# Rotary attention: batch two's queries and keys made inside batch one's main loop, with head means folded into the weights and gamma, beta and rotation folded into tables

## The edit

Batch one's queries and keys are made ahead of its main loop as before, by a new pipeline. Batch two's are made in steps 91 to 127 of batch one's main loop, a tile every three steps, and in steps 127 to 136 twenty of batch two's maxes run, two a step; its lead then has 17. Both batches' norms run first. The query and key weights have each head's mean subtracted once, on VectorE, while they are turned, so that projected queries and keys have mean zero. Gamma is multiplied into the cosine and sine tables and beta's share becomes a third table (`plus`), all made once on GpSimd; rotation reads the projection straight from PSUM. In batch two the deviation's inverse comes from GpSimd and the transposed queries and keys are copied by VectorE; in batch one ScalarE does both (with VectorE's reciprocal). The heads' groups are taken in reverse order, and the places for keys, queries and values grow so that batch two's can stand beside batch one's.

```diff
+    R = 3
+    PSTEPS = T + 4
+    EVERY = 3
+    LEAD = MU + AHEAD
...
+    FIRST = MAXES - LEAD
+    EARLY = FIRST + EVERY * PSTEPS
+    def next_batch(st, late):
+        s_, r = divmod(st - late - FIRST, EVERY)
+        return s_ if r == 0 and 0 <= s_ < PSTEPS else None
+    def early_maxes(i, st):
+        return [2 * (st - EARLY) + j for j in range(2)] if i == 0 and EARLY <= st < LAST + 1 else []
...
         @block.gpsimd
...
+            for n, to in ((0, by_cos), (1, plus)):
+                for j in range(2):
+                    pool.tensor_tensor(to[:, :, j, :], cos[:], gb[:, n, j, :].unsqueeze(1).to_broadcast([P, T, HD]), ALU.mult)
...
+            pool.tensor_tensor(plus[:], plus[:], plus2[:], ALU.add).then_inc(table, 1)
...
+            for t in range(T):
+                pool.wait_ge(m["sum2_done"], T + t + 1)
...
+                pool.tensor_scalar(hrs[:, t % 2, :], hsum[:, t % 2, :], HD * WS * WS * E3, None, ALU.add).then_inc(veps, 1)
...
+                pool.tensor_tensor(hrs[:, t % 2, :], hrs[:, t % 2, :], mhalf[:], ALU.pow).then_inc(m["hrs_done"], 1)
...
         @block.scalar
...
+            def rounded(i, t):
...
+                for to, at, step in ((qa[:, t], 0, 2), (ka[:, t % 2], H, 1)):
+                    ins = act.activation(to[:, :, 0:step + 1:step, :], qk[:, t % R, at:at + H, :].unsqueeze(2).to_broadcast([P, H, 2, HD]), ACT.Copy)
+                ins.then_inc(m["hi_done"], 1)
+            def squares(i, t):
...
+                act.activation(work[:, t % 2], got[:, 0, :].rearrange("p (h f) -> p h f", h=HK), ACT.Square).then_inc(m["sq_done"], 1)
...
+                    if i == 0:
+                        p = next_batch(st, 0)
+                        if p is not None and 0 <= p - 3 < T:
+                            rounded(1, p - 3)
+                        p = next_batch(st, 2)
+                        if p is not None and p < T:
+                            squares(1, p)
...
         @block.vector
...
+            def centre(n):
...
+                dve.tensor_reduce(wmean[:, n % 2, :], got, AX.X, ALU.add).then_inc(cen1, 1)
...
+            def turned_norm(i, t):
...
+                dve.tensor_reduce(hsum[:, t % 2, :], work[:, t % 2], AX.X, ALU.add).then_inc(m["sum2_done"], 1)
...
+                for n in range(2):
+                    to, frm = slice(n * half, (n + 1) * half), slice((1 - n) * half, (2 - n) * half)
+                    ins = dve.tensor_tensor(rot4[:, :, :, to], got[:, :, :, frm],
+                                            by_sin[:, t, :, to].unsqueeze(2).to_broadcast([P, 2, H, half]), ALU.mult)
...
+                dve.tensor_tensor(q4, got, by_cos[:, t].unsqueeze(2).to_broadcast([P, 2, H, HD]), ALU.mult).then_inc(m["c_done"], 1)
...
+                dve.tensor_tensor(q, q, rot[:], ALU.add).then_inc(m["add_done"], 1)
+            def scale(i, t):
...
+                if i == 0:
+                    dve.wait_ge(m["hdev_done"], t + 1)
+                    dve.reciprocal(hrs[:, t % 2, :], hsum[:, t % 2, :]).then_inc(m["hrs_done"], 1)
...
+                dve.tensor_tensor(q, q, hrs[:, t % 2, :].unsqueeze(2).to_broadcast([P, HK, HD]), ALU.mult).then_inc(m["scaled"], 1)
...
+                dve.tensor_tensor(q4, q4, plus[:, t].unsqueeze(2).to_broadcast([P, 2, H, HD]), ALU.add).then_inc(m["rope_done"], 1)
...
+                    if i == 0:
+                        p = next_batch(st, 0)
+                        if p is not None:
+                            if 0 <= p - 1 < T:
+                                turned_norm(1, p - 1)
+                            if 0 <= p - 2 < T:
+                                scale(1, p - 2)
+                            if 0 <= p - 3 < T:
+                                low_parts(1, p - 3)
+                            if 0 <= p - 4 < T:
...
+                                copy_turned(dve, 1, p - 4)
+                    for u in early_maxes(i, st):
+                        query_max(1, u)
...
         @block.tensor
...
+                    if i == 0:
+                        p = next_batch(st, 0)
+                        if p is not None and 0 <= p - 4 < T:
+                            turn_qk(1, p - 4)
+                        p = next_batch(st, 2)
+                        if p is not None and p < T:
+                            if p == 0:
+                                pe.wait_ge(m["xlo_done"], 2)
+                            qkv(1, p)
+                    for u in early_maxes(i, st):
...
+                        max_scores(1, u)
```

More of the change, by code:

```diff
@@ L598, in rotary_attention, with quad, pair_place, head_place @@
     NS = 3
+    R = 3
+    PSTEPS = T + 4
+    EVERY = 3
+    LEAD = MU + AHEAD
+    def quad(d):
+        return QUADS - 1 - d
+    def pair_place(i, p):
+        return p + 2 * i
+    def head_place(i, h):
+        return h + 8 * i
     def av_step(q):
@@ L618, in turn_steps, with main_uses @@
         return (QSTEPS * d - AHEAD + 1, QSTEPS * d - AHEAD + 2)
[L620 to L624, removed]
+    LAST = y_step(OUTS - 1)
+    FIRST = MAXES - LEAD
[5 more added lines that the diff above has]
+        return [2 * (st - EARLY) + j for j in range(2)] if i == 0 and EARLY <= st < LAST + 1 else []
+    MAXES_EARLY = 2 * (LAST + 1 - EARLY)
+    def main_uses(i, st):
+        if LEAD + st < MAXES:
+            yield "max", i, LEAD + st
         for d in range(1, QUADS):
@@ L627, in rotary_attention, with lead_uses, take @@
                 if st == turn_steps(d)[j]:
-                    ORDER.append(("turn", 2 * d + j))
-        for n in range(QUADS * QH):
+                    yield "turn", i, 2 * d + j
+        for n in range(OUTS):
             if st == out_step(n):
-                ORDER.append(("out", n))
-            if n >= (QUADS - 1) * QH:
+                yield "out", i, n
+            if n >= OUTS - QH:
                 if st == x_step(n):
-                    ORDER.append(("x", n % QH))
+                    yield "x", i, n % QH
                 if st == y_step(n):
-                    ORDER.append(("y", n % QH))
-    PLACE = {use: n for n, use in enumerate(ORDER)}
+                    yield "y", i, n % QH
+    def lead_uses(i):
+        for u in range(MAXES_EARLY if i else 0, LEAD):
+            yield "max", i, u
+        yield "turn", i, 0
+        yield "turn", i, 1
+    PLACE = {}
+    def take(*use):
+        PLACE[use] = len(PLACE)
+    for p in range(PSTEPS):
+        if p >= 4 and p - 4 < T:
+            take("t2", 0, p - 4)
+        if p < T:
+            take("qkv", 0, p)
+    for i in range(BATCH):
+        for use in lead_uses(i):
+            take(*use)
+        for st in range(LAST + 1):
+            for use in main_uses(i, st):
+                take(*use)
+            if i == 0:
+                p = next_batch(st, 0)
+                if p is not None and 0 <= p - 4 < T:
+                    take("t2", 1, p - 4)
+                p = next_batch(st, 2)
+                if p is not None and p < T:
+                    take("qkv", 1, p)
+            for u in early_maxes(i, st):
+                take("max", 1, u)
+    USED = list(PLACE)
     with ExitStack() as ctx:
         s = Store(nc, ctx, "attn_")
-        w_raw = s.sb("w_raw", [P, 3 * D // P + KD, D])
+        arena = s.sb("arena", [P, NP * GN])
+        xn = arena[:, 0:NT * D].rearrange("p (t d) -> p t d", t=NT)
+        w_raw = arena[:, NT * D:(NT + 3 * D // P + KD) * D].rearrange("p (t d) -> p t d", d=D)
+        prob = arena[:].rearrange("p (n q) -> p n q", n=NP)
         wq_raw, wp_raw = w_raw[:, 0:3 * D // P, :], w_raw[:, 3 * D // P:, :]
@@ L677, in rotary_attention @@
         attn = s.sb("attn", [P, T, H, HD])
+        spare = s.ps("spare", [P, KD, SEQ])
         pairs = [s.ps(f"pair{n}", [P, 2, GN]) for n in range(2)]
-        bank = [pairs[n // 2][:, n % 2, :] for n in range(4)] + [s.ps(f"bank{n}", [P, GN])[:] for n in range(4, 8)]
+        bank = [pairs[n // 2][:, n % 2, :] for n in range(4)] + [spare[:, n // 2, n % 2 * GN:(n % 2 + 1) * GN] for n in range(4)]
         bank16 = [b.bitcast(F16) for b in bank]
@@ L698, in rotary_attention, with turned @@
         NW = 3 * D // P + KD
+        QKB = 2 * D // P
+        def turned(i, c):
+            if i == 0:
+                return pairs[c][:].rearrange("p g t -> p (g t)")
+            return spare[:, c, :]
         def w_place(w, n):
@@ L725, in wait_slot, with copy_turned @@
                 eng.wait_ge(m["y_added"], seen(i, 2 * G2, 2 * k + 2))
+        def copy_turned(eng, i, t):
+            for n, (to, done) in enumerate(((kT, "kT_done"), (qT, "qT_done"))):
+                eng.wait_ge(m["turn2"], seen(i, 2 * T, 2 * t + n + 1))
+                out = to[:, pair_place(i, 0):pair_place(i, PAIRS), t * P:(t + 1) * P]
+                got = slot16(n, "t2", i, t).rearrange("p (h t) -> p h t", h=PAIRS)
+                if i:
+                    ins = eng.tensor_copy(out, got)
+                else:
+                    ins = eng.activation(out, got, ACT.Copy)
+                ins.then_inc(m[done], 1)
```

(146 more changed lines are left out.)

439 lines of the change are left out of this document (206 added, 233 removed).

## The computation

```python
x = layernorm(x, lnf_s, lnf_b)          # the trunk's last norm
h = layernorm(x)                        # no scale or shift
qkv = einsum('bsc,oc->bso', h, w_qkv).reshape(B, S, 3, H, D)
q = layer_norm(qkv[:, :, 0], q_gamma, q_beta)   # over the 16 values of a head
k = layer_norm(qkv[:, :, 1], k_gamma, k_beta)
v = qkv[:, :, 2]
q, k = q*cos + rotate_half(q)*sin, k*cos + rotate_half(k)*sin
attn = softmax(einsum('bqhd,bkhd->bhqk', q * D**-0.5, k), axis=-1)
out = einsum('bhqk,bkhd->bqhd', attn, v).reshape(B, S, C)
x = x + einsum('bsc,oc->bso', out, w_proj) + b_proj
```

## Where the time went without the edit

| what | value |
|---|---|
| time, median of 3 runs (lowest to highest) | 2946.42 us (2945.42 to 2953.75) |
| profiled execution, its own time | 2944.64 us |
| its span in the trace | 2942.8 us |
| PE busy | 2188.7 us (74%) |
| PEld busy | 1343.3 us (46%) |
| DVE busy | 1599.2 us (54%) |
| ACT busy | 1358.7 us (46%) |
| POOL busy | 338.9 us (12%) |
| maxes: line 875 on DVE, 256 of them | 303.9 us, 1223 ns each |
| exponentials: line 790 on ACT, 512 of them (with weights copies) | 269.1 us, 604 ns each |

### Profiler output for the unedited kernel

One profiled execution on the slowest core, in us unless ns is written; L12 is line 12 of the kernel. 1 busy time (PEld: TensorE's weight loads), 2 busy tenths in 40 slices (PEclk: granted clock), 3 DMA queues, 4 the chain that ended last, 5 costly groups with the idle time before them and its releaser, 6 DMA issues. The chain is left out here.

```text
span 2942.8 us, 40822 instructions
## 1 busy us (share of the span) xinstructions
PE 2188.7 (74%) x15418; PEld 1343.3 (46%) x15418; DVE 1599.2 (54%) x2680; ACT 1358.7 (46%) x2326; POOL 338.9 (12%) x404
## 2 busy tenths in 40 slices
PE   2988788854688646887179991566528999999998
PEld 1556455632112221212168881344315666666665
DVE  3655465546777267771457772787644334334332
ACT  2555355523277532676056761454314445445544
POOL 3000000013000031000310004234330000000000
PEclk8999899976599865899589996677558999999999
DMA  4010102200000000000167773000010000000000
GB/s 112 1 35 1 36 1 82 68 21 0 0 1 1 1 0 0 1 1 2 51 214 235 235 225 98 6 1 1 1 30 30 30 30 29 29 1 29 30 1 30
DMA packets 117814, 124.98 MB, mean 42 GB/s; under 512 B 33352, under 2 KB 95246, under 8 KB 117518
## 3 DMA queue, kind: packets, MB, share of 16 engines
q1 hardware_dynamic: 105104, 103.83, 11.7%
q0 software_dynamic: 3840, 10.49, 1.2%
q10 hardware_dynamic: 8704, 8.39, 0.8%
HBM read 99.62 MB, written 23.07 MB: 42 GB/s over the span
## 5 line engine op out<-in xcount | busy, mean ns | idle before, releaser
L875 DVE TENSOR_REDUCE attn_qa<-attn_pair 128x1 f16<-128x1024 f32 x256 | 303.9, 1223 | 85.0 <-PE attn_pair L1024 84.3
L1284 ACT ACTIVATE moe_hf<-moe_pH,moe_b 128x512 f32<-128x512 f32 x256 | 174.1, 680 | 362.3 <-PE moe_pH L1416 362.3
L790 ACT ACTIVATE attn_arena<-attn_bank 128x512 f32<-128x512 f32 x512 | 269.1, 604 | 100.4 <-PE attn_bank L1048 99.9
L1372 DVE TENSOR_TENSOR moe_hlo<-moe_hf,moe_hhi 128x512 f16<-128x512 f32 x256 | 176.9, 691 | 193.5 <-ACT moe_hhi L1293 192.2
L1432 PE MATMUL moe_pY<-moe_e_hi,moe_hlo 128*128 128x256 f16 x1024 | 279.1, 273 | 0.0
L1429 PE MATMUL moe_pY<-moe_e_hi,moe_hhi 128*128 128x256 f16 x1024 | 279.1, 273 | 0.0
L1431 PE MATMUL moe_pY<-moe_e_lo,moe_hhi 128*128 128x256 f16 x1024 | 279.1, 273 | 0.0
L1414 PE MATMUL moe_pH<-moe_xhi,moe_e_hi 128*128 128x512 f16 x512 | 196.7, 384 | 29.6 <-issue 10.4
L1024 PE MATMUL attn_pair<-attn_kT,attn_qT 64*128 64x512 f16 x512 | 191.6, 467 | 21.5 <-DVE attn_qa L875 10.9
L1415 PE MATMUL moe_pH<-moe_xlo,moe_e_hi 128*128 128x512 f16 x512 | 196.4, 384 | 0.0
L1416 PE MATMUL moe_pH<-moe_xhi,moe_e_lo 128*128 128x512 f16 x512 | 196.2, 383 | 0.0
(11 more groups left out here) (382 smaller groups left out, 5003.9 us busy)
## 6 DMA issues: line engine op xcount, KB each, us to landing
moe_up_raw<-in_L_ffn_w_gate_proj SPq DMA_DIRECT2D x32, 512.0 KB, 5.0
moe_up_raw<-in_L_ffn_w_up_proj SPq DMA_DIRECT2D x32, 512.0 KB, 6.4
moe_dn_raw<-in_L_ffn_w_down_proj SPq DMA_DIRECT2D x32, 512.0 KB, 3.7
moe_e_raw<-in_L_ffn_W SPq DMA_DIRECT2D x16, 1024.0 KB
trunk_w_raw<-in_L_tok_w SPq DMA_DIRECT2D x10, 1024.0 KB
rows_x<-trunk_zeros SPq DMA_DIRECT2D x8, 1024.0 KB, 10.9
moe_xr<-rows_x SPq DMA_DIRECT2D x32, 256.0 KB, 6.5
rows_y<-moe_yo ACTq DMA_DIRECT2D x32, 256.0 KB, 6.0
```

The lines of the kernel that those rows point to most:

```text
L790: act.activation(prob[:, n % NP, :], bank[4 + n % NS], ACT.Exp).then_inc(m["exp_done"], 1)
L875: dve.tensor_reduce(qa[:, t, h, MX, 0:1], slot(("max", u))[:], AX.XY, ALU.max, negate=True).then_inc(m["mx_done"], 1)
L1284: act.activation(hf[:, f % NH, :], pH[:, f % 2, :], ACT.Relu, scale=1.0 / WS, bias=b1[:, bass.ds(i * 2 + e, 1), f]).then_inc(m["hf_done"], 1)
L1372: dve.tensor_tensor(hlo[:, n, f, :], hf[:, f % NH, :], hhi[:, n, f, :], ALU.subtract).then_inc(m["hlo_done"], 1)
```

## Timing with the edit

The kernel now needs 4.4% less time.

The kernel after the change took 2819.14 us (median of 4 runs, 2816.64 to 2820.73), beside 2945.99 us for the kernel before: a ratio of 0.956, with a 95% interval of 0.9548 to 0.9571. The profiled span fell from 2942.8 to 2816.9 us. The prediction was 2842 us with a range of 2815 to 2868.

What follows compares the result with a forecast made beforehand. The prediction took VectorE to limit the late steps, TensorE and ScalarE just below. Its terms, -164 + 25 (late steps) + 12 (early maxes) + 20 (lead) + 3 (front) = -104 us, gave 2842 us, range 2815 to 2868.

Steps and rivals of the forecast that it cites:

- The front: Ahead of batch one's first max: first projection about 11 us later, shorter pipeline in return, 3 us added.
- the stretch between the batches: From batch one's last residual to the end of batch two's 37 lead maxes: 164 us taken out.
- the rest of the lead: Batch two's lead ahead of its main loop: 17 maxes left, 20 us.
- The late steps: Behind batch one's last max: making batch two's queries and keys there grows the stretch by 25 us.
- VectorE becomes the limit: Late steps: about 7.4 us of VectorE a tile, three-step period 7.5 to 8 us; TensorE and ScalarE just below.
- a copy of 1024 fp16 elements out of PSUM: VectorE's copies of turned tiles in the late steps: put at a max's 1.18 us each.
- counted as nearly quiet: GpSimd in the late steps: nearly quiet, so VectorE's pass of 512 takes 0.69 us instead of 1.10.
- Early maxes: Batch one's tail of some 16 us: twenty maxes are 23.6 us of VectorE, 12 us added.
- a wait for GpSimd: Batch one's making at the front: pipeline shorter by one such wait a tile, set against the 11 us delay.
- The slower outcome: Late-step periods wait in turn on three engines for two shared pairs: about 2965 us; chance of slower 0.04.

## Looking back

### Why the prediction was right in its range, and where its steps missed

**The main cause.** The change took 127 us off (2946.0 to 2819.1). With all of the change but the overlap, batch two's queries and keys made behind batch one's loop and no early maxes, the kernel took 2865.3 us. So 81 us come without any overlap, nearly all of them from a shorter preparing, and some 46 from hiding what is left of it under batch one's late steps. The shorter preparing has two parts: making a batch's queries and keys fell from 91.7 us to 56.7 in batch one (63.7 in batch two, without overlap), and the norms of both batches in one go take 50.2 us where two goes took 43.3 + 28.9.

**The total: within the range, in part by luck.** The prediction took 104 us off (2842 us, with 2815 to 2868 as the range), and the kernel lost 127: it came out 4 us above the range's lower end. The misses partly cancel. The front lost 31 us more than forecast and the main loops 9 us that were not forecast, while the stretch between the batches gave 11 us less and the small terms, told at the end of this section, cost 7.

**The stretch between the batches: nearly right in its sum, wrong in its reason.** The prediction took out the 164 us between batch one's last residual and the end of batch two's lead (the maxes ahead of a main loop), and paid 25 us for fuller late steps, 12 for early maxes in the tail and 20 for the rest of the lead: 107 us less. The traces show 230.1 us falling to 134.3 (both counted from batch one's last max), 96 less. But it put all of the gain down to overlap. Without overlap the same stretch takes 66.7 + 63.7 + 43.5 = 174 us, so overlap is worth 40 of these 96 us, and 56 had gone already.

**The late steps: right in size, not in reason.** The 25 us for making batch two's queries and keys in batch one's late steps (those behind its last max) measured 26.8 (92.7 us from the last max to the last residual with no early maxes, 65.9 before). The reason given was that VectorE becomes the limit, at 7.5 to 8 us a tile. A tile came every 5.9 to 6.9 us, and with each of batch two's turned (transposed) tiles copied twice the late steps grew by 3.5 us only (82.2 instead of 78.7), though VectorE had 10.5 us more to do in them. So it had some 7 us of room (10.5 less 3.5). TensorE was busy for 68.86 of 78.8 us there; that it set the rest is argued from this share and not shown by a run. Two terms were off: a copy of 1024 fp16 elements out of PSUM took 0.69 us where the prediction put it at a max's 1.18, and GpSimd, counted as nearly quiet, was busy for 46.73 us, with VectorE's passes at 0.69 us all the same.

**Early maxes: mis-sized.** The twenty maxes of batch two in batch one's tail, put at 12 us, lengthened it by 18.8 us (18 of them lie ahead of the last residual), and the lead became 20.8 us shorter: they hide 2 us. Without them the kernel took 2820.1 us, the same within the noise. VectorE had time there (without early maxes it is busy for 3.37 us of the 17.5 from the last turned copy to the last residual), so its load alone is not the reason; what is was not tried.

**The front: the step that failed.** The prediction added 3 us there, 11 for a later first projection less 8 for a wait for GpSimd; the front lost 28 (135.0 to 107.0 us). The delay measured 6.9 us, with both batches' norms ahead of that projection, and it is far outweighed by the making, 35 us shorter. The prediction saw a wait for GpSimd go, and took the rest of a tile's time as it was. The timeline of the kernel before shows what it missed, VectorE's first pass on two tiles and ScalarE's rounding between them:
```profile
710.95 0.69 DVE L947 TENSOR_REDUCE attn_hsum<-attn_arena 128x32 f32<-128x512 f32 x1 [2.71 <-ACT attn_arena L827]
717.43 0.72 ACT L843 ACTIVATE attn_qa<-attn_arena 128x256 f16<-128x256 f32 x2 [5.73 <-DVE attn_arena L976]
721.32 0.69 DVE L947 TENSOR_REDUCE attn_hsum<-attn_arena 128x32 f32<-128x512 f32 x1 [2.72 <-ACT attn_arena L827]
```
VectorE waits 2.72 us for ScalarE, and ScalarE waits 5.73 for VectorE, in one step of 10.37 us: neither is full, and both lie on the chain. The larger part is the drain, from the last tile's projection, the same work in both kernels, to the first max. TensorE in the kernel before, the end of that projection and the turning of the last tile:
```profile
715.64 0.27 PE L1014 MATMUL attn_bank<-attn_wThi,attn_xlo 128*128 128x256 f16 x1
...
756.54 1.01 PE L1115 MATMUL attn_bank<-ident,attn_arena 128*128 128x128 f16 x8 [1.27 <-ACT attn_qT L851]
```
In the kernel after, with VectorE's first pass on the last tile and the first max:
```profile
717.42 0.27 PE L1214 MATMUL attn_pair<-attn_wThi,attn_xlo 128*128 128x256 f16 x1
718.36 0.69 DVE L1096 TENSOR_REDUCE attn_hsum<-attn_work 128x32 f32<-128x512 f32 x1 [1.68 <-ACT attn_work L949]
...
729.29 1.01 PE L1308 MATMUL attn_pair<-ident,attn_ka 128*128 128x128 f16 x8
...
733.60 43.59 DVE L1001 TENSOR_REDUCE attn_qa<-attn_pair 128x1 f16<-128x1024 f32 x37 [4.45 <-PE attn_pair L1225]
```
From the end of the last projection to the first max it is now 15.9 us (717.69 to 733.60), before it was 44.9 (715.91 to 760.79). That drain is 29 of the 35 us, and six come from the tiles before it. Behind the last projection six tiles had still to be turned before, and four now. The clock is not what shortened the drain: eight transposes take 1.01 us at its end in both kernels.

**What made the making shorter.** Taking GpSimd's passes out of the kernel before brought 10.4 us a batch (91.7 to 81.3) and a step of 9.03 us, still with a wait of 3.25 one way and 4.39 the other. Moving the rounding, low parts and transposes one step later, and the projection's copy one step earlier, brought the step to 5.0 to 5.7 us, but the making only to 76.4 us, as its drain took 40.1 us (40.4 without these moves), with seven tiles to be turned behind the last projection. The remaining 20 us lie in the drain, read from the traces: the new pipeline leaves fewer tiles behind the last projection, and the tables do gamma, beta and rotation in fewer passes. No run took that apart, so which of these counts most stays open.

**Small terms.** The main loops ran 3.4 and 5.6 us shorter at a mean granted clock of 0.94 and 0.95 instead of 0.91 (1.0 is 2.4 GHz), in batch one behind a making at 0.76 instead of 0.61; why the clock differs in the loop was not tried. Batch two's late steps are 2.3 us longer, what follows attention 3.7 and what precedes it 0.9. The slower outcome that the prediction named (twelve periods of 14 us in the late steps and a front 25 us longer) adds up by its own terms to 2959 us, not 2965; the tiles every 5.9 to 6.9 us rule it out.

### What to carry to other kernels

Before crediting an overlap, ask what the hidden work costs now that its code has changed: a run of the new code in the old order separates the two, and here it moved 81 of 127 us to the other side. In a software pipeline over in-order engines, read the waits of both partners in one step: where each waits for the other, the step is the sum of their turns, and neither busy share shows it. Then read the drain, from the last tile's first step to the first use, as a pipeline of few tiles pays it each time: with a step added to undo the turns it held one tile more here and stayed at 40 us.

### What the runs showed of the hardware that was not expected

- GpSimd's passes slow only some of VectorE's. Beside its multiplications and additions a 128x512 pass with both inputs in SBUF took 1.09 to 1.23 us instead of 0.69, and a low part of 256 took 0.95 instead of 0.42; a pass with one input in PSUM stayed at 0.68. GpSimd's power of -1/2 (128x32, 5.46 us, from 944.79 us in the kernel after) left such a pass beside it, at 945.62 us, at 0.69. The Trainium skill, "GPSIMD Engine Reference", section "1. Specifications", has the two engines share SBUF interfaces and names VectorE instructions with two SBUF inputs among those that contend; the trace of a run with idle GpSimd passes beside the making agrees, with 0.69 to 1.23 us against an unchanged 0.68. Beside the power the measurement differs from it: no contention shows.
- VectorE copied 1024 fp16 elements a partition from PSUM in 0.69 us, where a max over 1024 fp32 elements took 1.18 (43.59 / 37). The Trainium skill, "VectorE: DVE Perf Modes", section "What auto-detection actually checks", has the engine take a doubled rate where every tensor is 16-bit with step one; the copy's 0.69 us beside 1.18 agrees with it, though the two passes differ in operation as well as in type.
